# The first load of a decoder kernel in two contiguous halves instead of four strided chunks, with more zero matmuls around it

## The diff under test

The four loads of `first` (each 128 rows of 2 KB, cut from rows of 8 KB in memory) become two loads, each of two chunks, with rows of 4 KB that lie one behind the other in memory; the host lays the input out so. Whoever waited for a chunk waits for its half. TensorE multiplies zeros 12 times in place of 8 before the first load, and twice between the two halves.

```diff
-        chunk_in = [sem(f"chunk_in{c}") for c in range(DC)]
+        half_in = [sem(f"half_in{j}") for j in range(2)]
...
-            for c in range(DC):
-                sp.dma_start(first[:, c, :], first_in[:, 2 * S * c:2 * S * (c + 1)]).then_inc(chunk_in[c], 16)
+            for j in range(2):
+                sp.dma_start(first[:, 2 * j:2 * j + 2, :].rearrange("p c n -> p (c n)"), first_in[j])\
+                    .then_inc(half_in[j], 16)
...
             for c in (0, 2):
-                act.wait_ge(chunk_in[c], 16)
-                act.wait_ge(chunk_in[c + 1], 16)
+                act.wait_ge(half_in[c // 2], 16)
                 nc.scalar.copy(xt4[:, 0, c:c + 2, :], x_f4[:, c:c + 2, :]).then_inc(x_hi, 1)
...
                 for c in range(DC):
-                    pe.wait_ge(chunk_in[c], 16)
+                    if c % 2 == 0:
+                        pe.wait_ge(half_in[c // 2], 16)
                     for h in range(2):
                         nc.tensor.matmul(qk_bank[h][:, P:3 * P], first_k[:, c, h * P:(h + 1) * P], x_f4[:, c, :],
                                          start=c == 0, stop=c == DC - 1)
...
                     if c > 0:
                         residual(c)
+                    if c == 1:
+                        keep_clock(2)
...
             pe.wait_ge(zeros_set, 1)
-            keep_clock(8)
+            keep_clock(12)
             first_pair()
...
             "first_in": np.concatenate([tiles(np.concatenate([other, own]).T).reshape(P, DC, S), first_k],
-                                       2).reshape(P, -1),
+                                       2).reshape(P, 2, -1).transpose(1, 0, 2).copy(),
```

## What the kernel has to compute

```python
def reference(x, ctx_4096, ...):
    q = jnp.einsum('bsd,de->bse', hidden_states, wq).reshape(B, S, H, DQ)
    kv = jnp.einsum('bsd,de->bse', hidden_states, wkv)
    k = kv[..., :H * DN].reshape(B, S, H, DN)
    v = kv[..., H * DN:H * (DN + DV)].reshape(B, S, H, DV)
    scores = jnp.einsum('bqhd,bkhd->bhqk', q[..., :DN], k) * scale
    probs = jax.nn.softmax(jnp.where(causal[None, None], scores, NEG_INF), axis=-1)
    attn = jnp.einsum('bhqk,bkhd->bqhd', probs, v).reshape(B, S, H * DV)
    ...
    x = _layernorm(x + _L0_attn_ref(...), axis=-1)
    x = _layernorm(x + _L0_xattn_ref(...), axis=-1)
    x = _layernorm(x + _L0_ffn_ref(...), axis=-1)
```

## The kernel as it stood

| what | value |
|---|---|
| time, median of 3 runs | 236.66 us (236.24 to 236.78) |
| the profiled execution's own time | 236.41 us |
| its span on the slowest core (core 5) | 234.6 us |
| spans of cores 0 to 7 | 229.9, 233.5, 229.7, 232.1, 231.4, 234.6, 233.7, 232.1 us |
| granted clock of cores 0 to 7 | 0.992, 0.985, 0.993, 0.992, 0.993, 0.983, 0.995, 0.993 |
| TensorE busy, core 5 | 223.4 us (95%) |
| VectorE, ScalarE, GpSimd busy | 164.1, 141.9, 19.0 us |
| first slices of 5.9 us: PE busy tenths, clock tenths | 6 5 9 9, 9 6 7 9 |

### Its profile

The page is one execution under the profiler, slowest core; times in us unless marked ns, Lnnn a source line. Parts: engine busy times, 40 slices in busy tenths (PEclk is TensorE's granted clock), DMA queues, the critical chain, the costliest instruction groups (busy, mean ns, idle before and its releaser), DMA issues.

```text
span 234.6 us, 4287 instructions; the slowest of 8 cores (229.7 to 234.6 us)
## 1 busy us (share of the span) xinstructions
PE 223.4 (95%) x1653; PEld 205.4 (88%) x1653; DVE 164.1 (70%) x344; ACT 141.9 (60%) x265; POOL 19.0 (8%) x16
## 2 busy tenths in 40 slices
PE   6599999999999999999999999999999999999980
PEld 2489999999999999999999999999999599988550
DVE  1226995969695866859594857759496588678744
ACT  2218987758585776768585866767586713453310
POOL 0000000040404032140100000000000100000300
PEclk9679999999999999999999999999999999999998
DMA  5999999574866849895947556473726243000001
GB/s 84 330 335 303 295 309 342 189 268 137 314 203 247 283 167 301 299 357 180 345 143 309 152 214 235 179 267 118 272 55 261 89 157 114 1 0 4 0 0 45
DMA packets 13700, 46.36 MB, mean 198 GB/s; under 512 B 1776, under 2 KB 2416, under 8 KB 13552
## 3 DMA queue, kind: packets, MB, share of 16 engines
q1 hardware_dynamic: 13392, 45.89, 57.9%
q10 hardware_dynamic: 288, 0.20, 0.3%
HBM read 45.82 MB, written 0.26 MB: 196 GB/s over the span
## 4 chain that ended last, share of the span: by engine, by line
PE 88%; issue 5%; DMA 3%; POOL 1%; DVE 1%; POOLq 0%; ACT 0%; SPq 0%; DVEq 0%
PE bank L842 67%; PE bank L850 8%; DMA first<-first_in 3%; PE bank L1037 3%; PE bank L942 3%; PE bank L894 2%; PE bank L881 1%; PE bank L856 1%; PE bank L1067 1%; PE bank L979 1%; POOL raw L388 1%; PE bank L888 1%; DVE raw L655 0%; POOLq L110 0%; POOL small L378 0%
## 5 line engine op out<-in xcount | busy, mean ns | idle before, releaser
L563 DVE TENSOR_TENSOR w_lo<-raw,w_hi 128x1024 fp32r<-128x1024 f32 (+1 forms) x69 | 82.3, 1214 | 7.4 <-ACT w_hi L397 5.9
L842 PE MATMUL bank<-w_hi,xt 128*128 128x256 f32 (+1 forms) x408 | 80.2, 287 | 0.0
L397 ACT CAST w_hi<-raw 128x1024 fp32r<-128x1024 f32 (+1 forms) x69 | 70.7, 1052 | 1.9 <-DMA raw<-w_stream 1.9
L842 PEld LDWEIGHTS bank<-w_hi,xt 128*128 128x128 f32 x408 | 65.1, 189 | 0.5
L842 PE MATMUL bank<-w_lo,xt 128*128 128x256 f32 (+1 forms) x204 | 57.7, 283 | 0.0
L842 PE MATMUL bank<-xt,w_hi 128*128 128x256 f32 x240 | 44.7, 284 | 0.0
L842 PEld LDWEIGHTS bank<-xt,w_hi 128*128 128x128 f32 x240 | 37.5, 188 | 1.3
L842 PEld LDWEIGHTS bank<-w_lo,xt 128*128 128x128 f32 x204 | 38.5, 188 | 0.2
L842 PE MATMUL bank<-xt,w_lo 128*128 128x256 f32 x120 | 33.6, 280 | 0.0
L592 DVE TENSOR_TENSOR at<-bank,at 128x256 fp32r<-128x256 f32 x15 | 6.4, 424 | 35.4 <-ACT at L424 35.4
L369 POOL TENSOR_TENSOR cols_lo<-raw,cols_hi 128x1024 fp32r<-128x1024 f32 (+1 forms) x7 | 15.0, 2146 | 98.5 <-DVE cols_hi L558 98.5
(11 more groups left out here) (134 smaller groups left out, 272.0 us busy)
## 6 DMA issues: line engine op xcount, KB each, us to landing
raw<-w_stream SPq DMA_DIRECT2D x70, 512.0 KB, 5.9
raw<-ctx_cols SPq DMA_DIRECT2D x6, 512.0 KB, 6.5
raw<-ctx_rows SPq DMA_DIRECT2D x6, 512.0 KB, 4.7
rows<-ffn_rows SPq DMA_DIRECT2D x1, 1152.0 KB, 8.7
first<-first_in SPq DMA_DIRECT2D x4, 256.0 KB, 8.1
raw<-ctx_rows SPq DMA_DIRECT2D x1, 256.0 KB, 3.2
raw<-ctx_cols SPq DMA_DIRECT2D x1, 132.0 KB, 6.5
mask<-mask_in SPq DMA_DIRECT2D x1, 128.0 KB, 11.9
```

The costliest lines, as they stand in the source:

```text
L397: nc.scalar.copy(parts(k)[0], raw_of(k)).then_inc(hi_done["act"], 1)
L563: nc.vector.tensor_tensor(lo, raw_of(k), hi.bitcast(F32), ALU.subtract).then_inc(lo_done["dve"], 1)
L842: ins = nc.tensor.matmul(out_, lhs(a, st), rhs(b, st), start=start and k == 0, stop=stop and k == n - 1)
```

## Timing with the edit

The edit saved 1.1% of the run time.

The changed kernel takes 233.94 us (median of 4 runs, 233.34 to 235.09) against 236.72 us for the kernel before in the runs beside it: a ratio of 0.9892, 95% interval [0.9858, 0.9926], or 2.8 us faster. The profiled execution took 233.71 us, with a span of 231.9 us on its slowest core.

The account below looks back on a forecast made before the run. The head was taken as bound by the arrival of `first`: landing at 8.0 us plus 5.2 gives 13.2 in place of 15.75, 2.5 us gained, 1.4 counted for the slowest core, so 235.2 us, range 233.4 to 237.8.

Parts of the forecast that it names:

- What bounds the head: At the head: arrival of `first`; TensorE waits 2.54 us for chunk 1, the clock falls, and `first` takes it until 15.75.
- The sum on one core: Profiled core's head: landing near 8.0 us plus 5.2 gives 13.2 us in place of 15.75, 2.5 us gained.
- The two zeros between the halves: Between the two halves of `first`: two zero matmuls cost 0.86 us, paid in full if the second half is in.
- The rate: TensorE at the head: wait shrinks from 2.54 to about 1.6 us, clock probably stays up, 16 matmuls cost 3.5 us.
- The reason given for the earlier landing: Load of `first`: fewer, longer rows and two issues less bring the landing near 8.0 us, against 9.20 before.
- 1.4 us counted of the 2.5: Whole kernel: the slowest core sets the time; core 6 gains only from an earlier landing, so 1.4 us is counted.
- The way to the other side: Head: half lands no earlier, clock fallen, chunk 0's matmuls (1.7 us) and two zeros follow: about 238.0 us; slower 0.25.

## Looking back

### Why the prediction had the direction right and the size too small

The main cause of the measured gain, from 236.72 to 233.94 us: the first load (`first`, with x and K's first weight) no longer reads memory with a pitch of 8 KB between its rows. What TensorE starts with is in at 4.2 to 7.8 us over the cores in place of 6.6 to 9.2, and the wait behind which TensorE can fall to half its rate shrinks; four more zero matmuls at the head shorten that wait further. With rows of 4 KB at a pitch of 8 KB, all else as changed, the kernel took 237.51 us; at a pitch of 12 KB it took 233.97. With the new layout but the old 8 zeros, and none between the halves, it took 235.42. Below, "q's product" is what TensorE does next after the 16 matmuls of K's first product.

- **What bounds the head: right.** The prediction said that the end is set by when TensorE is through K's first product, after a wait for `first` and at half rate. On all cores the span is 219.0 to 219.9 us more than the start of q's product, before and after; the latest start moved from 15.59 to 12.69 us.
- **The sum on one core: near, in part by luck.** For core 5 it said that the first half lands near 8.0 us and that 5.2 us later q's product starts, at 13.2, a gain of 2.5 us. On core 5 the half came at 6.88 and q's product started at 11.87, 3.7 us earlier than before, though its span fell by 2.8. The latest half of any core came at 7.79, and 4.9 us later q's product started there, at 12.69. That 8.0 is so near to 7.79 is luck, as the reason given for it doesn't hold (see below). The two zeros between the halves were put at 0.86 us, by reading the 0.43 us of each zero at the head as the cost of its weight load. It is the half rate: between the halves the same instruction takes 0.43 us for both. Without these two the kernel took 233.94 us, no difference that can be measured.
- **The rate: as forecast.** It said that TensorE's wait shrinks to about 1.6 us and that the clock probably stays up. In the changed kernel the longest wait for the first half is 1.49 us, and on all cores the eight matmuls behind it take 1.89 to 2.09 us, the full rate. How near that is to losing it isn't known: in the kernel before, a wait of 1.12 us ended at half rate on core 4 (3.76 us for eight) and one of 1.14 us at full rate on core 0 (1.99).
- **The reason given for the earlier landing: wrong.** "Fewer, longer rows and two issues less" is what the kernel with a pitch of 8 KB has, and its halves came at 6.86 to 9.39 us, as chunks 0 and 1 did before (6.63 to 9.24). With a pitch of 12 KB they came at 4.39 to 6.95. On core 5 the traffic from 4 to 8 us was 154 GB/s before, 157 with the longer rows at the old pitch, 222 with the change and 252 with the padded pitch. The Trainium skill (DMA: Bandwidth & Descriptors, in Latency and other measured facts) reports the same pattern at far larger pitches, 4 MiB and 8 MiB slow and a pad of 4 KiB restoring the full rate. The runs here agree on the cure, at a pitch of only 8 KB.
- **The step that failed: 1.4 us counted of the 2.5.** The latest span fell by 2.7 us (234.6 to 231.9) and the time by 2.8. The prediction said that core 6, with 233.7 us at a granted clock of 0.995, had little clock to win, and cut the gain by that. The mean granted clock didn't show what TensorE did. Core 6 of the kernel before, by stretch (the third column from the right is the granted clock) and in the timeline:

```profile
10.00:12.00 2.00, 2.00 (x8) 1.73 (x8) 0.82 (x2) 0.62 (x1) 0.00 (x0) 1.00 1.01 403
```

```profile
8.75 2.07 PE L894 MATMUL bank<-first 128*128 128x256 f32 x4 [1.24 <-DMA first<-first_in]
...
13.33 1.03 PE L894 MATMUL bank<-first 128*128 128x256 f32 x4
```

  Eight matmuls in 2 us, as many as at 0.50 on core 5, though the column says 1.00; four of those on `first` take 2.07 us, and 1.03 once the rate is back. Core 6 had nearly as much to win as core 5: the start of its q's product moved from 14.41 to 12.02 us and its span from 233.7 to 231.3, 2.4 us against core 5's 2.8. The loss from the low rate has to be read from the length of like matmuls. The Trainium skill (TensorE: Matmul & The Clock Gate, in Seeing it yourself) warns that the clock events of a trace can be unreliable, which this core bears out.
- **The way to the other side: real, but not this kernel.** The prediction named a half that lands no earlier, TensorE at half rate behind it, and 238.0 us. That is what happened with two halves whose rows kept the pitch of 8 KB, at 237.51 us: the halves, the zeros and the longer rows together lose 0.3% against the kernel before if the pitch is left as it was.
- **The zeros.** The layout alone gave 235.42 us; the zeros alone, in the kernel before, 235.71, not separable from no change. Together they give 233.94. The zeros can't be relied on without the early landing: with the zeros alone, on one core TensorE waited 3.15 us for the second chunk and took the four matmuls behind it in 2.07 us in place of 1.03.

### What to carry to other kernels

A load whose rows lie at a pitch of 8 KB can be slow while the queue looks busy (tried here: 8 KB, 12 KB, and rows one behind the other; no other spacing); lay each load out as one block, or pad the pitch, before making rows longer or loads fewer. Where TensorE waits for a load, count that wait twice over: the idle time, and the matmuls behind it that may run at half rate, which the duration of like matmuls shows and the granted clock may not. And look at every core for one event that predicts its span, here the start of q's product.

### What the runs showed of the hardware that was not expected

- 128 rows of 4 KB at a pitch of 8 KB: first half in at 6.86 to 9.39 us. The same rows at a pitch of 12 KB: 4.39 to 6.95 us. As one block: 4.23 to 7.79 us.
- TensorE at half rate with a granted clock of 1.00 in the records: eight plain float32 matmuls in 3.76 to 3.78 us in place of 1.99, after waits of 1.1 to 2.5 us. Equal waits didn't always end so (1.99 us on one core, 3.78 us on two others of one execution).
- In each pair of neighbouring cores one had its first half 2.0 to 3.6 us after the other with the change, and 1.7 to 2.6 us at the pitch of 12 KB. With four blocks of 256 KB the two were 0.1 to 0.4 us apart in three pairs and 1.6 in the fourth. Why isn't known.
- With four blocks of 256 KB, all cores began K's product between 5.13 and 6.29 us, and all six executions took 252 to 263 us, with a mean granted clock of 0.81 to 0.90 on two to eight cores; in the profiled one it was 0.81 from about 11 us on. The kernel before beside them took 236.46 us. The same fall came in 1 of 31 executions of the kernel before, in 1 of 4 without the zeros between the halves, in 1 of 4 at the pitch of 12 KB, and in none of the 29 of the change, the layout alone, the zeros alone and the pitch of 8 KB. The Trainium skill (TensorE: Matmul & The Clock Gate, in Seeing it yourself) names a current limiter at 13/16 of the clock for a whole die once three of its cores run dense matmuls. The value agrees. The condition doesn't: most executions here kept all eight cores at a mean granted clock of 0.98 to 1.00 with TensorE busy 95% of the span, and in the profiled one with four blocks it was cores 2 and 3 alone, with cores 0 and 1 of the die at 1.00 under the same work. That the more simultaneous start sets it off wasn't tried.
